# Runge-Kutta recurrence: one 256-column square and cube a stage, evictions then clips, the p clip ahead of the fourth cube

### Which function is being tuned?

```python
def derivative(q, p, drive, coupling, bias):
    dq = q - q ** 3 / 3.0 - p + drive + tanh(q) @ coupling.T + bias
    dp = EPSILON * (q + ALPHA - BETA * p)
    return dq, dp

# one step: k1..k4 = derivative at (q,p), (+DT/2 k1), (+DT/2 k2), (+DT k3)
q_next = clip(q + DT / 6.0 * (dq1 + 2 * dq2 + 2 * dq3 + dq4), -CLAMP, CLAMP)
p_next = clip(p + DT / 6.0 * (dp1 + 2 * dp2 + 2 * dp3 + dp4), -CLAMP, CLAMP)
# the output adds q_next to the layer's own input x
```

### What was edited?

Per stage one square over 256 columns (into one bank) and one cube over 256 columns take the place of two each over 128. In stage 3 the p clip goes ahead of the cube, and the four last VectorE operations run eviction, eviction, clip, clip in place of eviction, clip, eviction, clip. The sum for z lies in PSUM until its last term. In stage 2 the mixes run z, z, p_sum in place of z, p_sum, z. On GpSimd the output sum goes ahead of the first sum of p_sum; on ScalarE the two drive operations go to stages 1 and 2, one each.

```diff
-            def cubed(t, i, c):
-                dve.wait_ge(sq_ready3.sem, sq_ready3.at(t, C * i + c + 1))
-                dve.scalar_tensor_tensor(net["v"][:, c, :], sq_bank[c][:, 0:B], -OWN[i], q_of[i][:, c, :], ALU.add, ALU.mult).then_inc(v_ready.sem, 1)
-            def raised(t, i, c):
-                dve.wait_ge(v_ready.sem, v_ready.at(t, C * i + c + 1))
-                dve.wait_ge(coupled.sem, coupled.at(t, C * i + c + 1))
...
+            def cubed(t, i):
+                dve.wait_ge(sq_ready3.sem, sq_ready3.at(t, i + 1))
+                dve.scalar_tensor_tensor(net["v"].rearrange("p c b -> p (c b)"), sq_bank[:, 0:C * B], -OWN[i], q_of[i].rearrange("p c b -> p (c b)"),
+                                         ALU.add, ALU.mult).then_inc(v_ready.sem, 1)
+            def raised(t, i):
+                dve.wait_ge(v_ready.sem, v_ready.at(t, i + 1))
+                for c in range(C):
+                    dve.wait_ge(coupled.sem, coupled.at(t, C * i + c + 1))
...
-                mix(z, q_of[1], EXTRA[3]["q1"], z, z_ready3)
+                mix(z_sum, q_of[1], EXTRA[3]["q1"], z_sum, z_ready3)
+                dve.wait_ge(q_ready.sem, q_ready.at(t, 3 * C))
+                dve.wait_ge(z_ready3.sem, z_ready3.at(t, 3))
+                mix(z, q_of[2], EXTRA[3]["q2"], z_sum, z_ready3)
                 dve.wait_ge(p_sum_ready.sem, p_sum_ready.at(t, 1))
                 mix(p_sum, q_of[1], P_NEXT["q1"], p_sum, p_sum_ready)
-                dve.wait_ge(q_ready.sem, q_ready.at(t, 3 * C))
-                dve.wait_ge(z_ready3.sem, z_ready3.at(t, 3))
-                mix(z, q_of[2], EXTRA[3]["q2"], z, z_ready3)
-                cubed(t, 2, 0)
-                cubed(t, 2, 1)
-                raised(t, 2, 0)
-                raised(t, 2, 1)
+                cubed(t, 2)
+                raised(t, 2)
...
                 mix(net["p_raw"], q_of[3], P_NEXT["q3"], p_sum, p_raw_ready)
-                cubed(t, 3, 0)
                 dve.wait_ge(p_raw_ready.sem, p_raw_ready.at(t, 1))
                 dve.tensor_scalar(p0, net["p_raw"], CLAMP - P_SHIFT, -CLAMP - P_SHIFT, ALU.min, ALU.max).then_inc(p_ready.sem, 1)
-                cubed(t, 3, 1)
+                cubed(t, 3)
...
+                raised(t, 3)
                 for c in range(C):
-                    raised(t, 3, c)
                     clip_q(t, c)
```

```diff
 # GpSimd
-                pool.wait_ge(q_scaled_ready.sem, q_scaled_ready.at(t, 1))
-                pool.wait_ge(p_scaled_ready.sem, p_scaled_ready.at(t, 1))
-                pool.wait_ge(z_ready3.sem, z_ready3.at(t, 2))
-                pool.tensor_tensor(net["p_sum"], net["p_scaled"], net["q_scaled"], ALU.add).then_inc(p_sum_ready.sem, 1)
-
-                pool.wait_ge(z_ready3.sem, z_ready3.at(t, 4))
+                pool.wait_ge(y2_ready.sem, y2_ready.at(t, 2))
                 if before is not None:
                     sum_out(before)
+                pool.wait_ge(p_scaled_ready.sem, p_scaled_ready.at(t, 1))
+                pool.wait_ge(q_scaled_ready.sem, q_scaled_ready.at(t, 1))
+                pool.tensor_tensor(net["p_sum"], net["p_scaled"], net["q_scaled0"], ALU.add).then_inc(p_sum_ready.sem, 1)
 # ScalarE
-                    for c in range(C):
-                        act.activation(sq_bank[c][:, 0:B], q_of[i][:, c, :], ACT.Square, scale=(STEP[i] / 3) ** 0.5).then_inc(sq_ready3.sem, 1)
+                    act.activation(sq_bank[:, 0:C * B], q_of[i].rearrange("p c b -> p (c b)"), ACT.Square, scale=(STEP[i] / 3) ** 0.5).then_inc(sq_ready3.sem, 1)
...
-                    if i == 1 and ahead is not None:
-                        drive(ahead, 1 - par)
+                    if i in (1, 2) and ahead is not None:
+                        drive(ahead, 1 - par, i - 1)
```

More of the change, by code:

```diff
@@ L315, in build @@
         q_of = [view(f"q{i}", 256 * i, 256).rearrange("p (c b) -> p c b", c=C) for i in range(4)]
-        names = ("drive0", "drive1", "tanh", "v", "p0", "p_raw", "w0", "y1", "y2", "z", "p_scaled", "q_scaled", "p_sum", "outT")
+        names = ("drive0", "drive1", "tanh", "v", "p0", "p_raw", "w0", "y1", "y2", "z", "p_scaled", "q_scaled0", "p_sum", "outT")
         net = {n: view(n, 1024 + 256 * k, 256).rearrange("p (c b) -> p c b", c=C) for k, n in enumerate(names)}
@@ L319, in build @@
         q0_ident, q1_ident = view("q0_ident", 7424, P), view("q1_ident", 7552, P)
+        assert 1024 + 256 * len(names) <= 7424
         out_rows = view("out_rows", 8192, 256)
-        sq_bank, raw_bank = (bank[6], bank[7]), bank[5]
+        sq_bank, raw_bank, z_bank = bank[6], bank[5], bank[7]
         o2T = sb("o2T", [P, C, P])
@@ L378, in build @@
         drive_ready, consts3, shift_ready = sem("drive_ready", C), sem("consts3"), sem("shift_ready")
-        tanh_ready, sq_ready3, coupled, q_ready = (sem(n, 4 * C) for n in ("tanh_ready", "sq_ready3", "coupled", "q_ready"))
-        v_ready, q_raw_ready = sem("v_ready", 4 * C), sem("q_raw_ready", C)
-        p_ready, p_raw_ready, p_scaled_ready, q_scaled_ready = (sem(n, 1) for n in ("p_ready", "p_raw_ready", "p_scaled_ready", "q_scaled_ready"))
+        tanh_ready, coupled, q_ready = (sem(n, 4 * C) for n in ("tanh_ready", "coupled", "q_ready"))
+        sq_ready3, v_ready, q_raw_ready = sem("sq_ready3", 4), sem("v_ready", 4), sem("q_raw_ready", C)
+        p_ready, p_raw_ready, p_scaled_ready, q_scaled_ready = (sem(n, k) for n, k in (("p_ready", 1), ("p_raw_ready", 1), ("p_scaled_ready", 1), ("q_scaled_ready", 1)))
         w0_ready, y1_ready, y2_ready, z_ready3 = (sem(n, k) for n, k in (("w0_ready", 1), ("y1_ready", 1), ("y2_ready", 2), ("z_ready3", 4)))
@@ L1182, in send_out, with drive @@
                 act.activation(out_rows, bank[4][:, 0:D], ACT.Copy).then_inc(out_ready.sem, 1)
-            def drive(t, par):
-                if isinstance(t, int) and t == 0:
-                    act.wait_ge(shift_ready.sem, 1)
-                for c in range(C):
-                    act.activation(drive_of[par][:, c, :], x_feat[:, c, bass.ds(t, 1), :].rearrange("p t b -> p (t b)"), ACT.Identity,
-                                   bias=shift_col[:, c:c + 1]).then_inc(drive_ready.sem, 1)
+            def drive(t, par, c):
+                act.activation(drive_of[par][:, c, :], x_feat[:, c, t, :], ACT.Identity, bias=shift_col[:, c:c + 1]).then_inc(drive_ready.sem, 1)
             def scaled(t, src, dst, coef, ready, waited):
@@ L1200, in net_step @@
                         act.activation(net["tanh"][:, c, :], q_of[i][:, c, :], ACT.Tanh).then_inc(tanh_ready.sem, 1)
-                    for c in range(C):
-                        act.activation(sq_bank[c][:, 0:B], q_of[i][:, c, :], ACT.Square, scale=(STEP[i] / 3) ** 0.5).then_inc(sq_ready3.sem, 1)
+                    act.activation(sq_bank[:, 0:C * B], q_of[i].rearrange("p c b -> p (c b)"), ACT.Square, scale=(STEP[i] / 3) ** 0.5).then_inc(sq_ready3.sem, 1)
                     if i == 0:
-                        scaled(t, q_of[0], "q_scaled", P_NEXT["q0"], q_scaled_ready, (q_ready.sem, q_ready.at(t, C)))
-                        if before is not None:
-                            send_out(before)
-                    if i == 1 and ahead is not None:
-                        drive(ahead, 1 - par)
+                        scaled(t, q_of[i], f"q_scaled{i}", P_NEXT[f"q{i}"], q_scaled_ready, (q_ready.sem, q_ready.at(t, C * i + C)))
+                    if i == 0 and before is not None:
+                        send_out(before)
+                    if i in (1, 2) and ahead is not None:
+                        drive(ahead, 1 - par, i - 1)
                     if i == 3 and ahead is not None:
@@ L1213, in _ @@
             act.activation(q1_ident, ident[:, :], ACT.Copy, scale=EXTRA[2]["q1"]).then_inc(consts3.sem, 1)
-            drive(0, 0)
+            act.wait_ge(shift_ready.sem, 1)
+            for c in range(C):
+                drive(0, 0, c)
             scaled(0, net["p0"], "p_scaled", P_NEXT["p0"], p_scaled_ready, (p_ready.sem, 1))
@@ L1520, in mix @@
                 dve.scalar_tensor_tensor(dst, src, coef, other, ALU.mult, ALU.add).then_inc(done.sem, 1)
-            def cubed(t, i, c):
-                dve.wait_ge(sq_ready3.sem, sq_ready3.at(t, C * i + c + 1))
-                dve.scalar_tensor_tensor(net["v"][:, c, :], sq_bank[c][:, 0:B], -OWN[i], q_of[i][:, c, :], ALU.add, ALU.mult).then_inc(v_ready.sem, 1)
-            def raised(t, i, c):
-                dve.wait_ge(v_ready.sem, v_ready.at(t, C * i + c + 1))
-                dve.wait_ge(coupled.sem, coupled.at(t, C * i + c + 1))
-                dst = q_of[i + 1][:, c, :] if i < 3 else raw_bank[:, c * B:(c + 1) * B]
-                dve.scalar_tensor_tensor(dst, bank[2 * (i % 2) + c][:, 0:B], STEP[i], net["v"][:, c, :], ALU.mult, ALU.subtract)\
-                   .then_inc((q_ready if i < 3 else q_raw_ready).sem, 1)
+            def cubed(t, i):
[4 more added lines that the diff above has]
+                dve.wait_ge(v_ready.sem, v_ready.at(t, i + 1))
+                for c in range(C):
```

(33 more changed lines are left out.)

### Where does the old version spend its time?

One profiled execution on the slowest core, in us unless ns is written; L12 is line 12 of the kernel. 1 busy time (PEld: TensorE's weight loads), 2 busy tenths in 40 slices (PEclk: granted clock), 3 DMA queues, 4 the chain that ended last, 5 costly groups with the idle time before them and its releaser, 6 DMA issues.

```text
span 1983.3 us, 37692 instructions
## 1 busy us (share of the span) xinstructions
PE 1838.2 (93%) x14471; PEld 1372.2 (69%) x14471; DVE 1078.5 (54%) x2639; ACT 808.9 (41%) x1827; POOL 380.9 (19%) x301
## 2 busy tenths in 40 slices
PE   6999799899999999999999999999999995699888
PEld 6999676477567747765775677477667742488887
DVE  3444322453635554564545555454635545699998
ACT  2444343244334334333443443253334321266666
POOL 0266300140013004000400210040004004022222
PEclk9999799899999999999999999999999997799999
DMA  9225133031111301310311112022102000000000
GB/s 336 94 95 222 43 129 128 1 128 65 65 65 64 128 1 65 128 64 2 128 65 64 65 73 120 1 82 112 65 16 113 2 9 0 1 17 17 17 17 23
DMA packets 22577, 140.40 MB, mean 71 GB/s; under 512 B 1964, under 2 KB 9864, under 8 KB 17800
## 3 DMA queue, kind: packets, MB, share of 16 engines
q1 hardware_dynamic: 22408, 138.07, 17.8%
HBM read 120.90 MB, written 17.17 MB: 70 GB/s over the span
## 4 chain that ended last, share of the span: by engine, by line
issue 50%; PE 31%; DVE 9%; POOL 8%; DMA 1%; ACT 1%; SPq 0%; POOLq 0%; DVEq 0%; ACTq 0%
PE bank L741 7%; POOL rstd L552 7%; PE bank L690 4%; PE bank L680 4%; PE bank L792 3%; PE bank L981 3%; PE bank L974 3%; DVE arena L1520 3%; DVE arena L1532 1%; PE bank L785 1%; PE bank L814 1%; POOL arena L597 1%; PE bank L751 1%; POOL arena L572 1%; DMA arena<-in_L_cond_ada_w 1%
## 5 line engine op out<-in xcount | busy, mean ns | idle before, releaser
L1051 ACT ACTIVATE arena<-bank,col 128x512 f32<-128x512 f32 x448 | 306.8, 687 | 468.8 <-PE bank L741 312.7
L741 PE MATMUL bank<-xm_high,w_ring 128*128 128x512 f32 x1024 | 332.3, 400 | 4.0 <-DVE xm_low L1393 4.0
L552 POOL TENSOR_TENSOR rstd<-spread,minus_half 128x4 f32<-128x4 f32 x24 | 24.3, 1011 | 1111.1 <-DVE spread L1326 955.3
L792 PE MATMUL bank<-arena,w_out 128*128 128x512 f32 x512 | 228.2, 598 | 0.0
L741 PEld LDWEIGHTS bank<-xm_high,w_ring 128*128 128x128 f32 x1024 | 193.3, 189 | 47.2 <-DVE xm_low L1393 4.4
L741 PE MATMUL bank<-xm_low,w_ring 128*128 128x512 f32 x512 | 200.3, 391 | 0.0
L552 POOL TENSOR_TENSOR rstd<-ss,minus_half 128x32 f32<-128x32 f32 x32 | 172.8, 5427 | 109.4 <-DVE ss L1399 109.4
L1370 DVE STREAM_TRANSPOSE arena<-arena 32x512 f32<-32x512 f32 x256 | 179.9, 703 | 8.6
L792 PEld LDWEIGHTS bank<-arena,w_out 128*128 128x128 f32 x512 | 94.6, 190 | 114.3 <-issue 111.3
L741 PE MATMUL bank<-w_ring,xm_high 128*128 128x512 f32 x512 | 161.4, 396 | 0.0
L1051 ACT ACTIVATE arena<-bank 128x512 f32<-128x512 f32 x176 | 104.0, 595 | 125.4 <-PE bank L741 78.6
(11 more groups left out here) (138 smaller groups left out, 2883.2 us busy)
## 6 DMA issues: line engine op xcount, KB each, us to landing
w_ring<-w_parts SPq DMA_DIRECT2D x32, 3072.0 KB, 10.9
w_parts<-arena SPq DMA_DIRECT2D x24, 512.0 KB, 2.6
arena<-in_L_cond_qkv_w SPq DMA_DIRECT2D x12, 512.0 KB, 10.6
arena<-in_x SPq DMA_DIRECT2D x4, 1024.0 KB, 8.3
out_x<-arena SPq DMA_DIRECT2D x32, 128.0 KB, 1.7
w_out<-in_L_cond_out_w SPq DMA_DIRECT2D x1, 2048.0 KB, 18.5
w_f<-in_L_cond_ffn_w SPq DMA_DIRECT2D x2, 1024.0 KB, 15.5
arena<-in_L_cond_ada_w SPq DMA_DIRECT2D x1, 1536.0 KB, 14.3
```

The costliest lines, as they stand in the source:

```text
L552: pool.tensor_tensor(dst, src, minus_half[:, 0:n], ALU.pow).then_inc(dst_ready.sem, 1)
L741: last = mm(ps[:, :], narrow(c, n), wide(c, w), start=((c, n, w) == (0, 0, 0)), stop=((c, n, w) == last_pass))
L792: last = mm(y_bank[c][:, :], w_out[:, QUAD * q + h, c * P:(c + 1) * P], oT[:, h, :], start=(q == 0 and h == 0), stop=(q == QUADS - 1 and h ...
L1051: act.activation(dst, ps[:, 0:width], func, **kw).then_inc(ring.emptied_sem["act"], 1)
```

### How fast was the old version?

| what | value |
|---|---|
| median of 3 runs | 1986.36 us (1985.74 to 1987.42) |
| the profiled execution: its time / its span | 1985.07 us / 1983.3 us |
| busy in the stretch 1702 to 1982 us (the recurrence): VectorE | 253.09 us of 280 |
| the same stretch: TensorE / ScalarE / GpSimd | 241.95 / 172.72 / 69.99 us |
| granted TensorE clock in that stretch | 0.96 |

### What happened to the run time?

New time over old: 1.0035, so close to no change.

The changed kernel takes 1993.54 us, the median of 7 runs (1992.25 to 1995.43), against 1986.36 us of the kernel before (7 runs beside them, 1985.67 to 1988.46). The ratio is 1.0035, with a 95% interval of 1.0025 to 1.0044: slower by 7 us. The profiled execution took 1994.34 us, its span is 1992.6 us.

What follows compares the result with a forecast made beforehand. VectorE was taken to bound the recurrence: 7.82 us of operations plus five gaps, at half to two thirds of 0.10 each, make 8.15 us a step, 0.28 above 7.87; 32 steps add 9 us, giving 1995 us, range 1987 to 2003.

Steps and rivals of the forecast that it cites:

- VectorE's list bounds the step: Whole recurrence step, 7.87 us before: VectorE runs its list nearly without a pause; only stage 1's eviction waits for TensorE.
- stage 1 at 1.72 us: Stage 1, from stage 0's eviction to its own: stays at 1.72 us, since TensorE ends last there.
- The prices: VectorE operations: 256-column mix or cube lasts 0.42 us, independent ones start 0.33 apart; 128-column operations start 0.20 apart.
- five gaps: Behind dependent VectorE pairs (cube-eviction, z-z, p_raw-p clip): about half to two thirds of 0.10 us each.
- The growth: One step, p clip to p clip: 8.15 us, 0.28 above 7.87; 32 steps make 9 us.
- The savings: VectorE issue time per step: 0.26 us saved in cubes, 0.24 at the clips, outweighed by stalls of dependent pairs.
- The rival forecast: Gaps near nothing, earlier p clip starts TensorE sooner through w0: about 0.25 us a step gained, 1978 us; chance faster 0.17.

### Why was the prediction right?

The forecast was a step of 8.15 us, 9 us more in all, 1995 us; measured were 8.14 us a step by the trace, 7.2 us more in all, 1993.54 us. The main cause, shown by undoing it: the change puts VectorE operations that need one another side by side, so that the second waits for the whole of the first. With the z mixes of stage 2 (two sums in a row that build the term z) parted again by the p_sum mix, the kernel falls from 1993.54 to 1986.76 us (from 1.0035 to 1.0002 times the kernel before); with each 256-column cube, which the evictions read, in two halves again it falls to 1988.92 us (1.0007); with both it takes 1982.39 us (0.9977), less than the kernel before.

- The claim that VectorE's list bounds the step held for this change, outside stage 1. Over 31 steps VectorE was busy 233.78 us before and 234.83 us after, nearly the same, and the time grew by 7.3 us, 6.2 of them idle time of VectorE. Undoing either pair moved mainly the parts of the step where the pair stands: stage 2 from 2.05 to 1.86 us with the z mixes parted, the part from the p clip to stage 0's eviction from 2.97 to 2.81 with halved cubes.
- The forecast left stage 1 at 1.72 us, where VectorE's eviction waits for TensorE; it measured 1.73 us.
- The prices held. The forecast took a 256-column cube to last 0.42 us, as a mix does, and it does. It added 7.82 us of operations and five gaps of 0.33 us in all. The gaps measure 0.08 (cube to eviction, stage 3), 0.03 (the same, stage 0), 0.10 (z to z), 0.03 (cube to eviction, stage 2) and 0.04 (p_raw, the last sum of p, to the p clip), 0.28 in all, so the operations come to 7.86. That the sum is only 0.01 off is in part luck: the gaps were taken 0.05 too large and the rest 0.04 too small.
- The growth was forecast as 0.28 us a step. A usual step grew by 0.27 (7.87 to 8.14), the mean step by 0.24, because five of the 31 steps of the kernel before last about 0.2 us longer than the others and only one of the changed kernel does. Why they do stays open.
- The gap is not one size: it is 0.10 us where the chain of waits shows an instruction of VectorE's sequencer in it, 0.08 ahead of stage 3's eviction, which has three waits in the program, and 0.03 to 0.04 elsewhere. The Trainium skill, page "Perfetto Trace Analysis", section "Identifying Dependency Chains", says that an instruction that waits on multiple engines may get extra semaphore instructions in front. The trace shows a sequencer instruction of 0.02 us in the gap of 0.10 between the z mixes, though both semaphores waited for there are raised by VectorE itself.
- The savings were half right. The forecast named 0.26 us a step for the cubes and 0.24 for clips that no longer stand right behind their evictions, and let the dependent pairs outweigh them. The clips gave 0.27: two evictions and two clips take 0.79 us in place of 1.06. The cubes gave nothing, because an eviction follows: it starts 0.45 to 0.50 us after a whole cube's start, and 0.40 after that of two halves. With both pairs undone, 0.15 us a step is left as a gain (7.76 against 7.91): the 0.27 less 0.12 for the p clip right behind p_raw, a pair that was not undone.
- The rival forecast, 0.25 us a step faster and 1978 us if gaps vanish, was priced too high. With evictions then clips alone on the kernel before (1984.22 us), the part from the p clip to stage 0's eviction fell by 0.16 of the 0.24 us, and only 0.10 was left one stage later: TensorE, which waits for w0 from GpSimd, then sets the time at 4.48 us from the p clip to stage 1's eviction, against 4.58 before. With both pairs undone the kernel reached 1982.39 us, not 1978.
- The range, 1987 to 2003 us, was wider than the gaps needed, since the trace of the kernel before showed a gap with one wait (an eviction and its clip, 0.03 us) and one with two (0.10 us).

What was not tried: the single square, the new order on GpSimd, the split drive and the p clip ahead of the cube, each by itself. With all of them in place and the two pairs undone the kernel is faster than before, so together they carry no loss; what each is worth was not measured apart.

### What carries over to other kernels?

On an engine whose list has no slack, count start-to-start distances, not durations: two independent 256-column operations cost 0.33 us each here, a dependent pair the full 0.42 and a gap of 0.03 to 0.10. So merging two small operations into one is likely to pay only if something independent can stand between it and its reader; here, with the reader right behind, two halves, each followed later by its own reader, were cheaper although they are more work. Interleave chains (z, p_sum, z) for the same reason. Compare busy times over the same number of steps, and look where the saved time would meet the next engine's floor before counting all of it.

### What was not expected of the hardware?

Two 128-column cubes (0.20 us to each next start) ahead of two evictions bring the first eviction 0.40 us after the first cube's start, one 256-column cube 0.45 to 0.50 us: with more instructions the engine is sooner done, since the second half starts 0.20 us after the first, which lasts 0.28. The Trainium skill, page "VectorE: DVE Perf Modes", section "Rules for kernel authors", advises for chained VectorE operations to make their number small and not to mind the semaphores; this case's runs differ: 128 more VectorE instructions (four more in each of 32 steps) took the kernel from 1993.54 to 1988.92 us (from 1.0035 to 1.0007 times the kernel before), and a mix that waits for the one just ahead of it starts 0.52 us after that one's start, against 0.33 for an independent mix.
